# A graph network's last rows fetched with an accumulating DMA, onto a copied share, instead of added on VectorE

## The edit

The copies of the nodes' own share go into the buffer into which the rows are fetched. The fetch of a group waits for the copies of its tiles and adds what it reads to what is there. The addition on VectorE is gone, with its buffer and its semaphore; what waited for it waits for the rows' DMAs, and the staging of a group on VectorE gets a wait for them as well.

```diff
-        of_h, of_rows = (carve(n * J * ROW, J * ROW).rearrange("p (j f) -> p j f", j=J) for n in range(2))
+        of_rows = carve(0, J * ROW).rearrange("p (j f) -> p j f", j=J)
...
             for i, (a, n) in enumerate(END_GROUPS):
+                pool.wait_ge(h_kept, (a + n - 1) // 4 + 1)
+                pool.sem_inc(alone, 1)
                 for j in range(a, a + n):
                     pool.indirect_dma_start(of_rows[:, j, :], None, scan_rows,
-                                            bass.IndirectOffsetOnAxis(ap=end_idx[:, j:j + 1].bitcast(U32), axis=0))\
+                                            bass.IndirectOffsetOnAxis(ap=end_idx[:, j:j + 1].bitcast(U32), axis=0),
+                                            compute_op=ALU.add)\
                         .then_inc(rows_fetched[i], DMA)
...
-                    act.activation(of_h[:, 4 * q:4 * q + 4, :].rearrange("p (b t) f -> p b (t f)", b=2),
+                    act.activation(of_rows[:, 4 * q:4 * q + 4, :].rearrange("p (b t) f -> p b (t f)", b=2),
                                    ps[:, 2 * (q % 2):2 * (q % 2) + 2, 0:2 * ROW], ACT.Copy).then_inc(h_kept, 1)
...
             def square_u(i, a, n):
 
-                act.wait_ge(u_ready, i + 1)
+                act.wait_ge(rows_fetched[i], n * DMA)
                 act.activation(ends[:, a:a + n, :], of_rows[:, a:a + n, 0:HID], ACT.Square).then_inc(u_squared, 1)
...
             def gates(i0, i1):
 
-                act.wait_ge(u_ready, i1)
+                act.wait_ge(rows_fetched[i1 - 1], END_GROUPS[i1 - 1][1] * DMA)
...
-            def add_h(i, a, n):
-
-                dve.wait_ge(rows_fetched[i], n * DMA)
-                dve.wait_ge(h_kept, (a + n - 1) // 4 + 1)
-                rows_of = of_rows[:, a:a + n, :]
-                dve.tensor_tensor(rows_of, rows_of, of_h[:, a:a + n, :], ALU.add).then_inc(u_ready, 1)
-
...
                 if i >= 2:
                     dve.wait_ge(u_turned, i - 1)
+                dve.wait_ge(rows_fetched[i], n * DMA)
                 dve.tensor_tensor(stage[:, i % 2, 0:n, :], of_rows[:, a:a + n, 0:HID], per_node(rstd[:, a:a + n], HID), ALU.mult)\
                    .then_inc(u_staged, 1)
...
             for i, (a, n) in enumerate(END_GROUPS):
                 v = i - 2 if i >= 2 else None
-                add_h(i, a, n)
                 if i >= 3:
                     finish(i - 3, *END_GROUPS[i - 3])
```

More of the change, by code:

```diff
@@ L376, in build @@
         rows_fetched = [sem(f"rows_fetched{i}") for i in range(len(END_GROUPS))]
-        u_ready, u_squared, u_staged, u_turned, u_done, gate_done, v_done, v_added, v_squared = (sem(n) for n in (
-            "u_ready", "u_squared", "u_staged", "u_turned", "u_done", "gate_done", "v_done", "v_added", "v_squared"))
+        u_squared, u_staged, u_turned, u_done, gate_done, v_done, v_added, v_squared = (sem(n) for n in (
+            "u_squared", "u_staged", "u_turned", "u_done", "gate_done", "v_done", "v_added", "v_squared"))
         zero_ready, zero_stored = sem("zero_ready"), sem("zero_stored")
@@ L1296, in keep_h @@
                 if n > 2:
-                    act.activation(of_h[:, 4 * q:4 * q + 4, :].rearrange("p (b t) f -> p b (t f)", b=2),
+                    act.activation(of_rows[:, 4 * q:4 * q + 4, :].rearrange("p (b t) f -> p b (t f)", b=2),
                                    ps[:, 2 * (q % 2):2 * (q % 2) + 2, 0:2 * ROW], ACT.Copy).then_inc(h_kept, 1)
                 else:
-                    act.activation(of_h[:, 4 * q:4 * q + n, :].rearrange("p t f -> p (t f)"),
+                    act.activation(of_rows[:, 4 * q:4 * q + n, :].rearrange("p t f -> p (t f)"),
                                    ps[:, 2 * (q % 2), 0:n * ROW], ACT.Copy).then_inc(h_kept, 1)
             def square_u(i, a, n):
-                act.wait_ge(u_ready, i + 1)
+                act.wait_ge(rows_fetched[i], n * DMA)
                 act.activation(ends[:, a:a + n, :], of_rows[:, a:a + n, 0:HID], ACT.Square).then_inc(u_squared, 1)
```

## What the kernel has to compute

```python
src, dst = edge_index
msg_input = concatenate([node_feats[src], edge_sh, edge_radial], axis=-1)
h = silu(msg_input @ W1 + b1)
h = silu(h @ W2 + b2)
messages = h @ W3 + b3
aggregated = segment_sum(messages, dst, num_segments=6250)
update_input = concatenate([node_feats, aggregated], axis=-1)
gate = sigmoid(update_input @ G + gb)
u = silu(layernorm(update_input @ U1 + ub1, ln1_g, ln1_b))
update = layernorm(u @ U2 + ub2, ln2_g, ln2_b)
return node_feats + gate * update
```

## The kernel as it stood

| | before |
|---|---|
| median of 3 runs | 3269.66 us (3265.17 to 3280.62) |
| the profiled execution | 3269.67 us |
| its span | 3267.9 us |
| PE busy | 2855.3 us (87%) |
| DVE busy | 1494.1 us (46%) |
| ACT busy | 1474.7 us (45%) |
| POOL busy | 1565.7 us (48%) |
| L645, the fetch of last rows, in the chain that ended last | 1% |

### One profiled run, no edit

How to read it: one execution, slowest core, us unless ns; L and a number is a source line. 1 busy time by engine, 2 the same in 40 slices (tenths; PEclk the granted TensorE clock), 3 DMA queues, 4 the chain that set the end, 5 groups by cost and what they waited for, 6 DMA issues and landing times.

```text
span 3267.9 us, 60498 instructions
## 1 busy us (share of the span) xinstructions
PE 2855.3 (87%) x18211; PEld 2118.6 (65%) x18211; DVE 1494.1 (46%) x2261; ACT 1474.7 (45%) x2453; POOL 1565.7 (48%) x1663
## 2 busy tenths in 40 slices
PE   3599999949999969999989989999899988998994
PEld 2477777749989955666555555666566555665663
DVE  7999999973445542222222222222222222222227
ACT  2566666623332214444444444444444444444456
POOL 4000000000000017777777777777777777777765
PEclk8799999979999979999999999999999999999995
DMA  3133333329979966667777676666766777776752
GB/s 127 62 155 145 150 150 145 155 114 367 366 314 352 349 190 180 189 188 194 190 192 191 190 193 189 188 194 189 192 184 193 195 190 193 188 191 189 195 153 68
DMA packets 355148, 632.41 MB, mean 194 GB/s; under 512 B 42566, under 2 KB 251017, under 8 KB 336092
## 3 DMA queue, kind: packets, MB, share of 16 engines
q1 hardware_dynamic: 299973, 519.99, 47.6%
q0 software_dynamic: 54128, 110.18, 14.6%
q10 hardware_dynamic: 1001, 1.66, 0.1%
HBM read 391.13 MB, written 240.52 MB: 193 GB/s over the span
## 4 chain that ended last, share of the span: by engine, by line
PE 35%; POOL 34%; issue 13%; DMA 8%; DVE 6%; ACT 2%; POOLq 1%; DVEq 0%; ACTq 0%
POOL arena L632 33%; PE ps L769 17%; DMA arena<-p_tab,m_idx 7%; PE ps L785 7%; PE ps L943 3%; PE ps L962 2%; DVE arena L1787 2%; PE ps L952 1%; PE ps L940 1%; POOL arena L645 1%; ACT arena L1137 1%; PE ps L817 1%; PE ps L670 1%; POOL arena L573 0%; PE ps L658 0%
## 5 line engine op out<-in xcount | busy, mean ns | idle before, releaser
L632 POOL DMA_INDIRECT arena<-p_tab,m_idx x1563 | 1474.9, 944 | 1613.6 <-issue 1579.1
L2009 DVE TENSOR_TENSOR_SCAN arena<-arena,ps 128x512 f32<-128x512 f32 x391 | 500.4, 1280 | 1040.6 <-ACT ps L1260 1018.2
L943 PEld LDWEIGHTS ps<-ident,arena 128*128 128x128 f32 x3126 | 396.9, 199 | 499.7 <-DMA arena<-p_tab,m_idx 392.0
L962 PEld LDWEIGHTS ps<-w_fold,arena 128*128 128x128 f32 x3128 | 563.1, 200 | 209.6 <-issue 209.6
L943 PE MATMUL ps<-ident,arena 128*128 128x128 f32 x3126 | 475.2, 297 | 186.9 <-DMA arena<-p_tab,m_idx 184.8
L1255 ACT ACTIVATE arena<-ps 128x512 f32<-128x512 f32 x391 | 233.5, 597 | 875.3 <-PE ps L943 875.3
L962 PE MATMUL ps<-w_fold,arena 128*128 128x192 f32 x3128 | 600.0, 337 | 0.0
L769 PE MATMUL ps<-arena 128*128 128x195 bf16 (+1 forms) x4802 | 480.9, 247 | 32.2 <-DVE arena L1729 31.6
L769 PEld LDWEIGHTS ps<-arena 128*128 128x128 f16 x4802 | 416.6, 98 | 63.0 <-DVE arena L1729 31.7
L940 PE MATMUL ps<-arena,weights 17*128 17x512 f32 x782 | 440.0, 642 | 1.3 <-issue 1.3
L952 PE MATMUL ps<-arena,weights 128*128 128x512 f32 x782 | 437.8, 644 | 0.0
(11 more groups left out here) (255 smaller groups left out, 1516.7 us busy)
## 6 DMA issues: line engine op xcount, KB each, us to landing
arena<-count_d SPq DMA_DIRECT2D x98, 1568.0 KB, 8.6
scan_rows<-arena SPq DMA_DIRECT2D x391, 384.0 KB, 3.4
arena<-keep_d SPq DMA_DIRECT2D x391, 256.0 KB, 4.6
count_d<-arena SPq DMA_DIRECT2D x49, 1568.0 KB, 5.2
arena<-p_tab,m_idx POOLq DMA_INDIRECT x1563
arena<-attr_in SPq DMA_DIRECT2D x391, 34.0 KB
p_tab<-ends SPq DMA_DIRECT2D x12, 256.0 KB, 5.2
wide<-hT_d SPq DMA_DIRECT2D x1, 1617.0 KB
```

Source lines behind the costliest of these rows:

```text
L632: pool.indirect_dma_start(m_rows[:, k, t, :], None, p_tab, bass.IndirectOffsetOnAxis(ap=m_idx[:, k, t:t + 1].bitcast(U32), axis=0))\
L943: last = pe.matmul(x[:, t * P:(t + 1) * P], m_rows[:, k, t, :], ident[:, :], start=False, stop=(t == tiles_of - 1), skip_group_check=True)
L962: last = pe.matmul(m_back[h][:, t * ROW:(t + 1) * ROW], m_scan[:, k % SCAN_RING, e_at:e_at + P], w_fold[:, :], start=True, stop=True)
L2009: dve.tensor_tensor_scan(m_scan[:, k % SCAN_RING, :], m_mask[:, k, :], m_term[k % TERM_RING], before, ALU.mult, ALU.add).then_inc(e1.scan_ ...
```

## Expected

The change was taken to act only in the last 95 us: 49 serial GpSimd fetches, then a chain of about 34 us. Terms -3.5 - 0.7 + 1 gave about -3 us, so 3267 us, range 3260 to 3288.

## On the chip

The kernel needs nearly the same time, 0.46% more.

| | before | after |
|---|---|---|
| median | 3280.12 us (36 runs, 3265.03 to 3291.06) | 3293.78 us (36 runs, 3283.26 to 3307.67) |
| ratio to before | | 1.0046, 95% interval 1.0034 to 1.0058 |
| span of the profiled execution | 3267.9 us | 3297.0 us |
| first fetch to the last VectorE instruction | 91.9 us | 109.1 us |

The changed kernel is slower by 0.46%, or 15.1 us of 3280 (0.0046 of 3280.12 us; the two medians as they stand differ by 13.7 us). The before of this comparison is that of 36 runs; the three known ahead, with 3269.66 us, are among them.

A forecast was written before the change was run, and what follows sets the result against it.

The forecast's parts named there:

- a price in the landing alone: At the fetches' landing: an accumulating fetch must also read its destination; 1 us more allowed, once, since fetches overlap.
- A longer issue: GpSimd, 42 fetches ahead of the tail's chain: twice 0.94 us each adds 40 us; slower by over 0.5%: 0.17.
- the wait that went with it: Ahead of finishing an older group: five operations move into idle time, variance follows square; 2.5 to 4 us with the addition.
- the addition near the end: VectorE's addition at 3248.99, in line with its finishing there: removing it saves 0.7 us.
- The new wait: Fetches waiting for the copies: costs nothing, as the second copy ends at 3173.45 us, before the first fetch at 3174.02.

## Review

### Why the prediction was wrong

It forecast about 3 us less (3267 us, no change within 0.5%, with 0.17 for slower by over 0.5%), and the kernel became slower by 0.46% (0.34 to 0.58%), 3293.8 us against 3280.1 of the kernel before in the same comparisons. That is still within 0.5% by the ratio, since 15 us are a small part of 3280, but the sign was wrong: the stage that changed grew by 17.6 us where 3 less were forecast. Of the 27 us between 3267 and 3293.8, 10.5 are the kernel before itself, whose three runs known ahead had a lower median (3269.66 us) than all 36.

**The cause.** An indirect fetch that accumulates keeps GpSimd for 1.540 us, a plain one for 0.946 us. The fetches are issued one after the other, and 42 of them stand ahead of the chain that ends the kernel: from the first to the 42nd it took 76.65 us and not 55.20. With the fetches alone made plain again, in the otherwise changed kernel, that stretch took 54.06 us, and the ratio to before went from 1.0046 to 0.9987 (0.9970 to 1.0004).

**The step that failed.** The prediction gave the accumulation a price in the landing alone, 1 us, once. This term was about right (2.66 to 3.51 us for the 42nd fetch). But the sum took the issue on GpSimd as unchanged. A longer issue was named only as the way to a slower kernel, at twice the 0.94 us and 40 us in all. It became 1.63 times as long, and 41 steps of 0.594 us are 24.4 us. Nothing in the profile of the kernel before priced it, but it did show that this instruction is repeated 49 times with only 0.3 us between two, in series with the end. A doubtful cost there had to be multiplied by 42 in the likeliest case too, and not only in the unlikely one.

**What came back.** Of the 24.4 us, 2.9 came back, which the prediction did not have: beyond their medians the fetches up to the 42nd lost 4.1 us before and 1.2 us after (55.20 us less 41 steps of 1.246, 76.65 less 41 of 1.84). A fetch that begins while VectorE adds the rows, or stages them, takes longer. In the kernel before, five fetches were held up by an addition, 2.2 us together, and three by a staging, 1.7 us; in the changed kernel there is no addition, and three were held up by a staging, 0.9 us. With a VectorE pass put back where the addition stood, the accumulating fetches lost 6.7 us more, 6.5 of them in the five fetches that began during that pass.

**The gain was real, and larger than forecast.** 3.2 to 4.7 us were expected from the missing addition, by the wait that went with it and by the addition near the end. From the 42nd landing to the end it took 28.94 us after and 34.00 us before. A kernel with accumulating fetches and with a VectorE pass put back took 33.99 us there, which shows that the gain is that of the pass and of its place ahead of the finishing of an older group. The mechanism is the forecast one, and it is seen in the first steps after the landing: in the changed kernel ScalarE's square starts 0.02 us after it, and VectorE's variance right behind the square, 1.0 us after the landing. Before, the addition, five finishing operations and the mean stood between, and the variance began 5.4 us after the landing. So this part gave 4.4 us where 2.5 to 4 were expected; the rest, 0.7 us, is that of the addition near the end, as forecast.

**The new wait** was said to cost nothing, since the second copy of the nodes' own share was done at 3173.45 us and the first fetch began at 3174.02. That compared the wrong times. The fetch begins some 0.9 us after what releases it, and that was the last store of rows, landed 0.30 us ahead of the copy's end:

```profile
3170.56 2.59 DMA scan_rows<-arena
```

In the changed kernel the copy is what releases the first fetch. It starts 0.36 us later, 4.34 us behind the start of the last copy of edge rows and not 3.98; the changed kernel with plain fetches has the same 4.34.

**What the longer issue consists of** is settled only in part. With a third of the bytes in each row it took 1.540 us, with plain fetches 0.944: bytes are not it. With 64 rows it took 1.412 us, and 0.909 us with plain fetches. The difference falls from 0.59 to 0.50 us, so by estimate some 0.41 us are paid for each instruction and the rest for its rows. What GpSimd does in these 0.41 us no run showed. The Trainium skill, DMA: Bandwidth & Descriptors, section "Anatomy of one DMA — SWDGE (gpsimd) path", calls the generation of descriptors a small part of a DMA's fixed time, and puts most of that into the receipt of the write. Here GpSimd is busy for 0.946 us of the 2.7 to the landing, or for 1.540 of 3.5; how much of that is the generation of descriptors no run shows. In a row of indirect fetches this busy time, and not the landing, sets how fast they follow each other.

The parts add up: +0.36 +21.45 +0.85 -5.06 = +17.6 us by the traces, against 15.1 us (11 to 19) by the times.

### What to carry to other kernels

An accumulating indirect DMA saves a pass of another engine, but here it cost 0.59 us more of GpSimd's time for each instruction. Where GpSimd issues such DMAs back to back and the end waits for them, multiply that by their number ahead of the wait and hold it against the pass. Here it was 24.4 us against 5.1 behind the last wait and 2.9 that the fetches were no longer held up. Most of the pass stood in time in which VectorE waited for rows, while the fetches were in series with the end; that is what made it a loss here.

To price a new wait, compare the end of what it waits for with the release of the instruction so far, and not with its start.

### What the runs showed of the hardware

- An accumulating fetch of 128 rows took 1.540 us to issue with rows of 192 floats and with rows of 64; a plain one 0.946 and 0.944 us. It made 96 more packets than the plain one with 192 floats, and 112 more with 64.
- With 64 rows the issue took 1.412 us accumulating and 0.909 us plain: half the rows save only 0.13 and 0.04 us.
- The landing took 2.7 us plain and 3.5 us accumulating (medians).
- An accumulating fetch that began 0.17 us after a VectorE pass of 1.56 us with both inputs in SBUF took 2.80 us and not 1.54; a plain one that began 0.52 us into an addition of 1.56 us took 1.85 us and not 0.95. A plain one that began 0.11 us into a VectorE reduction of 1.09 us, which has one input, took 0.95 us as ever. With such a pass put back beside the accumulating fetches the kernel was at 1.0094 of before, and 6.5 us of that were this hold-up.
